# Four graph layers in one pipeline: the second pair of score matrices on two other PSUM banks

## The chip, the cores and the metric

The kernel runs on one core of a Trainium2 chip. Its metric is the device time of one execution in microseconds. Three runs took 2622.87, 2627.22 and 2623.06 us; the median is 2623.06 us.

## The reference, cut to what matters

64 graphs of 256 nodes with 256 features go through four layers, each followed by a residual sum and a layer norm. All graphs share the weights and one 256 x 256 adjacency matrix.

```python
x = layernorm(x + relu(softmax(mask(leaky((x@W1) @ (x@W2).T))) @ (x@W3)))      # layer 0
x = layernorm(x + elu(softmax(mask(leaky(s1[:, None] + s2[None, :]))) @ (x@W)))  # layer 1, s1 and s2: columns of x@W@a
x = layernorm(x + two_graph_layers_with_mlps(x))                                 # layer 2
q, k, v = (split_in_4_heads(x @ w.T + b) for w, b in (q, k, v weights))          # layer 3, heads of 64
x = layernorm(x + merge(softmax(mask(q @ k.T / 8)) @ v) @ wo.T + bo)
```

## The kernel before, in words

**Work and tiles.** One graph is one item t of a software pipeline. A matrix of 256 x 256 lies as two halves of 128 partitions. A product in full precision is made from two parts of each operand (hi and lo) in three passes, so 256 x 256 x 256 is 12 matmuls of 128 x 128 weights and 256 columns (`product3`, L288). PSUM has eight banks, and each step writes a fixed one.

**Order of the work.** The work on a graph is cut into steps, named by a letter and the layer (a step on several engines has the same name on each: `n2` on TensorE is a product, on ScalarE the copy of that product out of PSUM). Each engine has a written order of its steps, `ORDERS` (L8 to L14); `name:s` means that in iteration k the step is done for graph k - s. `run` (L21) goes through the order for k = 0, 1, 2, ...; so all layers of different graphs are at work in one iteration, and before iteration 7 or after 63 some steps are missing (fill and drain). Semaphores alone tie the engines together. Each engine does its steps strictly in its order, so a step that waits holds up all behind it; SP's order holds the DMA issues.

**The steps that the change and the prediction touch.**
- Layer 3 on TensorE: `q4` (bank 6), `k4` (bank 7) and `v4` (bank 6) are products. `s40` and `s42` (L498, L505, both through `scores`, L488 to L496) make the scores of heads 0 and 1, and of heads 2 and 3. A head has 64 features, so these matmuls use 64 rows of the array, two heads side by side, one in bank 7 and the other in bank 6. As both steps use these two banks, `s42` waits until VectorE has read heads 0 and 1, and the order has the products `w2` and `v2` between the two.
- VectorE reads the scores: `s40` to `s43`, one per head (L1080 to L1091), adds the mask and counts `nmx4`. ScalarE's `p40` to `p43` make the exponentials, VectorE's `p40` to `p43` the reciprocals, POOL's `d40` to `d43` and `p40` to `p43` the products with them, VectorE's `x40` and `x42` turn 32 x 32 blocks, SP's `o40`, `o42`, `i40`, `i42` send them through memory, and TensorE's `a4` multiplies them with v; `y4` is the last product.
- Layer 0: `g0`, `h0`, `s0` on TensorE all use bank 0, one behind the other (L348 to L359), and VectorE's `e0` reads the scores out of it. SP's `o0` and `i0` send the turned scores through memory, ScalarE's `t0` copies them in, and `a0` uses them. `o1`, `i1`, `t1` do the same for layer 1, `o3`, `i3`, `t3` for layer 2; `o5` and `i5` send the residual of layer 2 (`e3` waits for `o5`, whose source is the tile that `e3` writes).
- Bank 1 holds in turn `h1`, `f1`, `m2`, `f3` and `n2`. `f3` is two transposes that spread a column for layer 2's scores; ScalarE's `u3` makes the scores in the bank, VectorE's `e3` reads them and counts `nmax2`. `n2` is the second half of a product of layer 2, copied by ScalarE's `n2` (L639).
- `x0` is four transposes of layer 0's output on bank 2; `d2` sums columns on bank 5; `w2` and `v2` are products on banks 5 and 4 that VectorE's `v2` reads (tile `att`); `c2` writes banks 4 and 5 next.
- POOL's `n4` norms the final output, SP's `st` stores it, and VectorE's `y4` for the next graph waits for that store. `st4` and `ag4` are the statistics of the last norm.

A step that writes a bank waits until the step before it there has been read; `enter` (L342) keeps for each bank which semaphore tells that:

```python
def enter(b, leaves, n):
    if b in tenants:
        pe.wait_ge(S[tenants[b][0]], tenants[b][1])
    tenants[b] = (leaves, n)
```

Of the kernel before, what the change touches and what calls it, by code (L numbers as in the profile page):

```python
# [13 lines left out]
}  # L14
# [1262 lines left out]
```

## Time and profile before

| what | before |
|---|---|
| median of three runs | 2623.06 us |
| the profiled execution, its own time | 2623.28 us |
| its span, first to last instruction | 2621.5 us |
| TensorE busy, over the span | 2492.3 us (95%) |
| VectorE, ScalarE, POOL busy | 86%, 75%, 73% |
| matmuls | 21064 |
| chain that ended last | TensorE 88%, VectorE 5% |

"Busy" is time in which an engine has an instruction at work. TensorE's matmuls overlap: one takes about 0.28 us from start to end, and the next starts some 0.12 us behind it. A TensorE that is always busy can therefore still lose time, which is seen in the distances between starts. Times inside the profile run from the span's start.

### The profile page before, as it was taken

Reading aid. Unit: us, or ns where it says so; the run is one execution under the profiler, and the core shown is the slowest. Engines: PE = TensorE matmul, PEld = TensorE weight load, DVE = VectorE, ACT = ScalarE, POOL = GpSimd, SP = SyncE. Lnnn points to the kernel's source line nnn. Section 1 sums busy time; section 2 is a strip of 40 time slices with the busy share of each in tenths; the row PEclk is TensorE's granted clock in tenths of the full one; section 3 lists DMA queues with packets and bytes.
Section 4 is the critical chain, followed back from the end, with each engine's and each line's share of the span. In section 5 each row is a group of like instructions: output and inputs, shape, how many; then the busy total and the mean of one; then the engine's idle time right before and its main releaser. Section 6 shows DMA issues by size and latency. Waiting matters only on the chain.

```text
span 2621.5 us, 63997 instructions
## 1 busy us (share of the span) xinstructions
PE 2492.3 (95%) x21064; PEld 2379.1 (91%) x21064; DVE 2250.0 (86%) x6252; ACT 1967.4 (75%) x4737; POOL 1913.3 (73%) x2439
## 2 busy tenths in 40 slices
PE   5789999999999999999999999999999999999973
PEld 4789999999999999999999999999999999998862
DVE  3478899889999999998998999999889989998874
ACT  2468877887887788778878877887887788787642
POOL 2457777877787877778787777878777787777542
PEclk8899999999999999999999999999999999999986
DMA  4214444444444444444443444444444444443333
GB/s 142 66 52 125 131 141 128 128 138 129 134 125 145 127 126 141 130 137 125 143 129 123 137 135 133 128 139 130 131 128 142 128 127 139 129 137 108 103 101 89
DMA packets 317112, 329.63 MB, mean 126 GB/s; under 512 B 35312, under 2 KB 248688, under 8 KB 316784
## 3 DMA queue, kind: packets, MB, share of 16 engines
q1 hardware_dynamic: 316784, 325.54, 41.4%
q8 instruction: 172, 2.82, 0.5%
q14 instruction: 156, 1.28, 0.2%
HBM read 174.41 MB, written 150.99 MB: 124 GB/s over the span
## 4 chain that ended last, share of the span: by engine, by line
PE 88%; DVE 5%; DMA 2%; POOL 2%; ACT 1%; issue 1%; SPq 1%; POOLq 0%; DVEq 0%; ACTq 0%
PE ps L288 60%; PE ps L407 6%; PE ps L406 6%; PE ps L520 4%; PE ps L494 4%; PE ps L298 3%; PE ps L304 2%; PE ps L434 1%; POOL p L1210 1%; DMA scratch_pro<-act 1%; DVE p L1100 1%; SPq L245 0%; DMA scratch_o<-sco 0%; DVE o2T_lo L784 0%; DVE act L925 0%
## 5 line engine op out<-in xcount | busy, mean ns | idle before, releaser
L1210 POOL TENSOR_TENSOR p<-p,rd 128x512 f32<-128x512 f32 x256 | 342.6, 1348 | 5.5
L1135 POOL TENSOR_TENSOR proT_lo<-sco,proT_hi 128x512 fp32r<-128x512 f32 x128 | 166.1, 1297 | 163.9 <-ACT proT_hi L536 163.9
L1147 POOL TENSOR_SCALAR xn<-act,nmean,rstd 128x256 f32<-128x256 f32 x384 | 237.0, 626 | 47.7 <-DVE act L1051 35.4
L762 ACT ACTIVATE p<-p,nmx 128x256 f32<-128x256 f32 x512 | 252.8, 496 | 10.9 <-DVE nmx L1085 10.9
L549 ACT ACTIVATE sco<-sco,nmax 128x256 f32<-128x256 f32 x384 | 192.4, 502 | 43.1 <-DVE nmax L848 38.4
L1157 POOL TENSOR_TENSOR act<-act,x 128x512 f32<-128x512 f32 x64 | 83.2, 1300 | 167.9 <-ACT act L599 167.9
L1085 DVE CUSTOM_DVE_ANT_0 p<-ps,mask 128x256 f32<-128x256 f32 x512 | 188.3, 414 | 15.3 <-PE ps L494 13.8
L848 DVE CUSTOM_DVE_ANT_0 sco<-ps,mask 128x256 f32<-128x256 f32 x384 | 145.0, 415 | 53.7 <-ACT ps L539 39.4
L784 DVE TENSOR_TENSOR xnT_lo<-ps,xnT_hi 128x512 fp32r<-128x512 f32 x192 | 129.7, 676 | 61.7 <-ACT xnT_hi L536 61.7
L1142 POOL TENSOR_TENSOR rstd<-vare,mhalf 128x2 f32<-128x2 f32 x256 | 178.0, 695 | 0.0
L1100 DVE STREAM_TRANSPOSE p<-p 128x1024 f32<-128x1024 f32 x128 | 158.6, 1239 | 19.1 <-POOL p L1210 18.6
L288 PE MATMUL ps<-h_lo,proT_hi 128*128 128x256 f32 x512 | 154.0, 301 | 16.9 <-POOL proT_lo L1135 12.4
L697 ACT ACTIVATE o3T<-ps,b2m 128x256 f32<-128x256 f32 x128 | 53.8, 471 | 153.5 <-PE ps L288 153.5
L1135 POOL TENSOR_TENSOR o1Tp_lo<-o1T,o1Tp_hi 128x1024 fp32r<-128x1024 f32 x64 | 153.5, 2398 | 12.8 <-ACT o1Tp_hi L536 10.6
L288 PE MATMUL ps<-xnT_lo,w_mlp_hi 128*128 128x256 f32 x512 | 151.2, 295 | 9.0 <-DVE w_fc_lo L796 4.5
L406 PE MATMUL ps<-w_fc_lo,o1Tp_hi 128*128 128x258 f32 x512 | 151.1, 295 | 4.3 <-DVE hfc_lo L951 3.8
L288 PE MATMUL ps<-o2T_lo,w_mlp_hi 128*128 128x256 f32 x512 | 146.6, 286 | 9.0 <-DVE act L925 9.0
L288 PE MATMUL ps<-pfcp_lo,hfc_hi 128*128 128x256 f32 x512 | 150.3, 293 | 0.0
L520 PE MATMUL ps<-p4T,v 128*64 128x256 f32 x1024 | 128.7, 394 | 20.1 <-DMA p4T<-scratch 20.1
L1135 POOL TENSOR_TENSOR pfcp_lo<-pfcp,pfcp_hi 128x512 fp32r<-128x512 f32 x64 | 83.4, 1303 | 87.4 <-ACT pfcp_hi L536 87.4
L288 PE MATMUL ps<-h_hi,proT_lo 128*128 128x256 f32 x512 | 146.7, 286 | 0.0
L288 PE MATMUL ps<-h_hi,proT_hi 128*128 128x256 f32 x512 | 146.5, 286 | 0.0
(238 smaller groups left out, 12345.4 us busy)
## 6 DMA issues: line engine op xcount, KB each, us to landing
scratch<-p SPq DMA_DIRECT2D x128, 512.0 KB, 3.0
p4T<-scratch SPq DMA_DIRECT2D x512, 128.0 KB, 3.5
scratch_pro<-act SPq DMA_DIRECT2D x192, 256.0 KB, 2.3
sco<-scratch_pro SPq DMA_DIRECT2D x768, 64.0 KB, 1.9
x0Tp<-in_xT SPq DMA_DIRECT2D x64, 256.0 KB, 2.6
x<-in_x SPq DMA_DIRECT2D x64, 256.0 KB, 2.8
scratch_o<-sco SPq DMA_DIRECT2D x64, 256.0 KB, 2.1
o3r<-scratch_o SPq DMA_DIRECT2D x256, 64.0 KB, 2.4
```

The costliest lines, as they stand in the source:

```text
L288: ins = nc.tensor.matmul(dst(m), lhs[a][:, k, (off + m) * P:(off + m + 1) * P], rhs[b][:, k, :], start=(k == 0 and i == 0), stop=(k == kt ...
L406: nc.tensor.matmul(ps[:, 4, 0:C2], lhs, WP["fc"][b][:, k, 0:C2], start=(k == 0 and i == 0), stop=(k == HT - 1 and i == 2))
L407: ins = nc.tensor.matmul(ps[:, 5, 0:C], lhs, WP["fc"][b][:, k, C2:], start=(k == 0 and i == 0), stop=(k == HT - 1 and i == 2))
L520: ins = nc.tensor.matmul(bank[6][g * HD:(g + 1) * HD, c, :], v4[:, k, h * HD:(h + 1) * HD], p4Tv[:, c, g, k, :, :, :], start=(k == 0), sto ...
L549: ins = nc.scalar.activation(sco[i][:, :, m, :], sco[i][:, :, m, :], ACT.Exp, scale=-1.0, bias=nmax[i][:, m:m + 1], accum_out=den[i][:, m: ...
L762: ins = nc.scalar.activation(rows_, rows_, ACT.Exp, scale=-1.0, bias=nmx4[:, h, m:m + 1], accum_out=den4[:, h, m:m + 1])
L1085: ins = V.tensor_tensor_reduce(p4v[h // 2][:, h % 2, m, :, :, :].rearrange("p w b j -> p w (b j)"), bank[7 - h % 2][:, m, :].rearrange("p ...
L1100: V.transpose(p4[c][:, :, :], p4[c][:, :, :]).then_inc(S["p4x"], 1)
L1135: return G.tensor_tensor(lo, whole, hi.bitcast(fp32), ALU.subtract)
L1142: G.tensor_tensor(rstd[i][:, :], vare[i][:, :], mhalf[:, :], ALU.pow).then_inc(s_rs, 1)
L1147: ins = G.tensor_scalar(xn[:, m, :], y[:, m, :], nmean[i][:, m:m + 1], rstd[i][:, m:m + 1], ALU.add, ALU.mult)
L1210: G.tensor_tensor(rows_, rows_, rd4[:, h, :].unsqueeze(2).unsqueeze(3).broadcast_to([P, NT, QUADS, CT * QP]), ALU.mult).then_inc(S["p4n"], 1)
```

## The change

The scores of heads 2 and 3 go to banks 0 and 1 in place of 6 and 7, and `s42` stands directly behind `s40`. Bank 0's three steps of layer 0 now take part in the bookkeeping of `enter`. All five orders are new.

```diff
 ORDERS = {
-    "sp": "o42:8 i40:8 i42:8 lt:0 st:9 o1:3 i1:3 o5:6 o0:1 lx:1 i0:1 o3:6 i3:6 o40:7 i5:6",
-    "pe": "x0:2 d2:5 v4:7 n2:4 s40:7 w2:5 v2:5 s42:7 a1:3 h1:2 c2:4 g0:0 a0:1 a3:6 f1:2 r2:4 h0:0 m3:5 s0:0 x1:3 f2:4 a4:7 x3:6 m2:3 y4:7 h3:5 q4:6 k4:6 f3:5",
-    "ac": "g0:1 z2:6 a3:7 b3:7 a0:2 r2:5 u1:3 h0:1 m3:6 o3:6 s0:1 x1:4 p1:3 a4:8 x3:7 f2:5 p0:1 w2:5 x2:5 h3:6 m2:4 q4:7 l0:0 u3:6 k4:7 p3:6 t1:3 n2:4 o2:4 p40:7 x0:2 t0:1 p41:7 y2:5 p42:7 t3:6 h1:2 p43:7 a1:3 k2:5 c2:4",
-    "dv": "v2:5 p41:7 s42:7 s43:7 i2:5 n2:5 p42:7 h1:2 x40:7 p43:7 b1:3 i3:6 a1:3 j2:5 c2:4 g0:0 x42:7 c3:6 z2:5 b3:6 a3:6 st1:3 ag1:3 r3:6 h0:0 z3:6 st3:6 r2:4 ag3:6 st0:1 ag0:1 e1:2 o3:5 x1:3 f2:4 t1:2 a4:7 x3:6 e0:0 b2:4 y4:7 st4:7 h3:5 t0:0 ag4:7 q4:6 e3:5 k4:6 v4:6 i0:0 d2:4 q2:4 t3:5 s40:6 rb2:4 s41:6 x0:1 p40:6 i1:2",
-    "po": "n3:7 v0:2 n4:9 m3:6 n0:2 w2:5 k4:7 l0:0 t1:3 v4:8 m2:4 d40:7 t0:1 p40:7 d41:7 p41:7 t3:6 d42:7 d43:7 p42:7 p43:7 y1:3 a0:1 v1:3 n1:3 v3:6",
+    "sp": "i40:8 i42:8 lt:0 st:9 o1:3 o5:6 o0:1 i1:3 i0:1 i5:6 lx:1 o3:6 i3:6 o40:7 o42:7",
+    "pe": "q4:7 k4:7 f3:6 d2:5 v4:7 n2:4 x0:2 s40:7 s42:7 w2:5 v2:5 a1:3 h1:2 c2:4 g0:0 a0:1 a3:6 r2:4 h0:0 f1:2 m3:5 s0:0 f2:4 x1:3 a4:7 x3:6 m2:3 y4:7 h3:5",
+    "ac": "k2:6 c2:5 g0:1 z2:6 a3:7 b3:7 a0:2 h0:1 u1:3 r2:5 m3:6 o3:6 s0:1 x1:4 p1:3 a4:8 x3:7 f2:5 p0:1 w2:5 x2:5 h3:6 m2:4 q4:7 l0:0 u3:6 k4:7 t1:3 p3:6 t0:1 n2:4 o2:4 p40:7 x0:2 p41:7 p42:7 p43:7 a1:3 y2:5 t3:6 h1:2",
+    "dv": "b1:3 n2:5 ag4:8 h1:2 i2:5 a1:3 c2:4 j2:5 x42:7 g0:0 c3:6 z2:5 b3:6 a3:6 st1:3 r3:6 ag1:3 z3:6 h0:0 st3:6 r2:4 ag3:6 st0:1 o3:5 ag0:1 e1:2 f2:4 x1:3 e0:0 t1:2 a4:7 x3:6 b2:4 t0:0 y4:7 h3:5 q4:6 e3:5 k4:6 v4:6 i3:5 d2:4 t3:5 q2:4 rb2:4 s40:6 s41:6 s42:6 p40:6 x0:1 i0:0 s43:6 i1:2 p41:6 st4:7 p42:6 v2:4 p43:6 x40:6",
+    "po": "k4:8 w2:5 l0:0 t1:3 t0:1 m2:4 d40:7 p40:7 d41:7 p41:7 d42:7 p42:7 d43:7 p43:7 t3:6 v4:8 y1:3 a0:1 v1:3 n1:3 v3:6 n3:6 v0:1 m3:5 n4:8 n0:1",
 }
...
+    SCORE_BANKS = (7, 6, 0, 1)
...
             def g0(t):
                 pe.wait_ge(S["x0Tl"], t + 1)
-                wait(pe, S["nmax0"], t)
+                enter(0, "g0", t + 1)
                 product3(half_of(0), A0, x0Tp, CT, CT).then_inc(S["g0_mm"], 1)

             def h0_(t):
+                pe.wait_ge(S["x0Tl"], t + 1)
+                enter(0, "h0", t + 1)
+                product3(half_of(0), x0Tp, WP["W3"], CT, NT).then_inc(S["h0_mm"], 1)
+
+            def s0(t):
                 pe.wait_ge(S["g0"], t + 1)
-                product3(half_of(0), x0Tp, WP["W3"], CT, NT).then_inc(S["h0_mm"], 1)
-
-            def s0(t):
-                pe.wait_ge(S["h0"], t + 1)
+                enter(0, "nmax0", t + 1)
                 product3(half_of(0), gT, x0Tp, CT, NT).then_inc(S["s0_mm"], 1)
...
-                            ins = nc.tensor.matmul(bank[7 - g % 2][:, m, :], ...
+                            ins = nc.tensor.matmul(bank[SCORE_BANKS[g]][:, m, :], ...
...
             def s40(t):
                 pe.wait_ge(S["qT"], t + 1)
                 pe.wait_ge(S["kT"], t + 1)
-                enter(6, "nmx4", HEADS * t + 2)
-                enter(7, "nmx4", HEADS * t + 2)
+                enter(SCORE_BANKS[0], "nmx4", HEADS * t + 2)
+                enter(SCORE_BANKS[1], "nmx4", HEADS * t + 2)
                 scores(0)

             def s42(t):
                 pe.wait_ge(S["qT"], t + 1)
                 pe.wait_ge(S["kT"], t + 1)
-                enter(6, "nmx4", HEADS * t + 4)
-                enter(7, "nmx4", HEADS * t + 4)
+                enter(SCORE_BANKS[2], "nmx4", HEADS * t + 4)
+                enter(SCORE_BANKS[3], "nmx4", HEADS * t + 4)
                 scores(2)
...
-                        ins = V.tensor_tensor_reduce(..., bank[7 - h % 2][:, m, :]...
+                        ins = V.tensor_tensor_reduce(..., bank[SCORE_BANKS[h]][:, m, :]...
```

Read as a cycle, TensorE's order differs in four places: `x0` stands behind `n2` instead of ahead of `d2`, `s42` directly behind `s40`, `f1` behind `h0` instead of ahead of `r2`, and `f2` ahead of `x1`. A step at the end of the order with stage s and one at the start with stage s + 1 are the same place in the cycle (`q4:6` and `q4:7`).

## Rows read from the trace of the kernel before

**Rows 1.** Busy time by stretch (us, each engine busy and its instructions, granted clock, DMA).

```profile
315.20:2371.70 2056.50, 2054.49 (x17715) 1971.45 (x17714) 1869.89 (x5240) 1654.40 (x3996) 1620.15 (x2052) 1.00 0.44 132
```

**Rows 2.** TensorE in order of time around `s42` (start, length, what).

```profile
1235.91 0.28 PE L288 MATMUL ps<-pfcp_hi,hfc_hi 128*128 128x256 f32 x1
1236.12 0.39 PE L494 MATMUL ps<-kT_lo,qT_hi 64*128 64x256 f32 x2
...
1236.81 0.28 PE L494 MATMUL ps<-kT_hi,qT_hi 64*128 64x256 f32 x2
1237.03 0.39 PE L288 MATMUL ps<-h_lo,proT_hi 128*128 128x256 f32 x1
1237.25 0.28 PE L288 MATMUL ps<-h_hi,proT_lo 128*128 128x256 f32 x1
1237.37 0.28 PE L288 MATMUL ps<-h_hi,proT_hi 128*128 128x256 f32 x1
```

**Rows 3.** TensorE in order of time: `f3`, `x0`, and the first of `v4` and `n2`.

```profile
1228.25 0.38 PE L304 MATMUL ps<-ident,cols 128*128 128x128 f32 x2
1228.46 0.60 PE L298 MATMUL ps<-ident,xn 128*128 128x128 f32 x4
...
1229.37 0.28 PE L288 MATMUL ps<-w_wvT_lo,xnT_hi 128*128 128x256 f32 x1
...
1230.75 0.28 PE L288 MATMUL ps<-xnT_lo,w_mlp_hi 128*128 128x256 f32 x1
```

**Rows 4.** VectorE in order of time: `q4`, and the last read of `e3`.

```profile
1227.96 0.88 DVE L1066 SCALAR_TENSOR_TENSOR qT_lo<-ps,bq,qT_hi 128x256 fp32r<-128x256 f32 x2
...
1230.20 0.08 DVE L848 DVE_READ_ACCUMULATOR2_ANT nmax<- 128x1 f32 x1
```

**Rows 5.** A disturbed iteration in order of time: `e3` on VectorE, then TensorE's `n2`.

```profile
1383.47 0.42 DVE L848 CUSTOM_DVE_ANT_0 sco<-ps,mask 128x256 f32<-128x256 f32 x1 [2.59 <-DMA scratch_o<-sco]
...
1384.17 0.08 DVE L848 DVE_READ_ACCUMULATOR2_ANT nmax<- 128x1 f32 x1
...
1384.40 0.35 PE L288 MATMUL ps<-xnT_lo,w_mlp_hi 128*128 128x256 f32 x1 [1.43 <-DVE nmax L848]
1384.59 0.28 PE L288 MATMUL ps<-xnT_hi,w_mlp_lo 128*128 128x256 f32 x1
```

**Rows 6.** ScalarE in order of time: `p3` (first pass), `n2`, `t0`.

```profile
1230.32 0.51 ACT L549 ACTIVATE sco<-sco,nmax 128x256 f32<-128x256 f32 x1
...
1232.31 0.84 ACT L644 ACTIVATE o1T<-ps,w_b 128x256 f32<-128x256 f32 x2 [0.38 <-PE ps L288]
...
1235.61 0.62 ACT L536 ACTIVATE gT_hi<-sco 128x512 fp32r<-128x512 f32 x1
```

**Rows 7.** Costliest groups: VectorE's reading of the scores (busy, mean ns | idle before).

```profile
L1085 DVE CUSTOM_DVE_ANT_0 p<-ps,mask 128x256 f32<-128x256 f32 x512 | 188.3, 414 | 15.3 <-PE ps L494 13.8
```

**Rows 8.** VectorE's `v2`, then TensorE's `h1` and `c2`, in order of time.

```profile
1236.48 1.20 DVE L982 TENSOR_TENSOR att<-ps,rdb 128x1024 f32<-128x1024 f32 x1
...
1238.56 0.28 PE L288 MATMUL ps<-w_W__lo,xnT_hi 128*128 128x258 f32 x1
...
1240.00 0.29 PE L406 MATMUL ps<-w_fc_lo,o1Tp_hi 128*128 128x258 f32 x1
```

**Rows 9.** POOL's `m3`, then SP's `o1` and `i1`, in order of time.

```profile
1259.89 1.29 POOL L1135 TENSOR_TENSOR o3Tp_lo<-o3T,o3Tp_hi 128x512 fp32r<-128x512 f32 x1
...
1260.44 0.41 SPq L236 DMA_DIRECT2D scratch_pro<-act  x1
1262.80 1.74 SPq L245 DMA_DIRECT2D sco<-scratch_pro  x4
```

**Rows 10.** DMA issues (count, KB each, median us from issue to landing).

```profile
scratch_pro<-act SPq DMA_DIRECT2D x192, 256.0 KB, 2.3
sco<-scratch_pro SPq DMA_DIRECT2D x768, 64.0 KB, 1.9
```

**Rows 11.** TensorE in order of time: the last graph's `s42`, in the drain.

```profile
2592.14 0.39 PE L494 MATMUL ps<-kT_lo,qT_hi 64*128 64x256 f32 x2 [1.76 <-DVE nmx L1085]
```

More of the change, by code:

```diff
@@ L349, in g0 @@
                 pe.wait_ge(S["x0Tl"], t + 1)
-                wait(pe, S["nmax0"], t)
+                enter(0, "g0", t + 1)
                 product3(half_of(0), A0, x0Tp, CT, CT).then_inc(S["g0_mm"], 1)
             def h0_(t):
-                pe.wait_ge(S["g0"], t + 1)
+                pe.wait_ge(S["x0Tl"], t + 1)
+                enter(0, "h0", t + 1)
                 product3(half_of(0), x0Tp, WP["W3"], CT, NT).then_inc(S["h0_mm"], 1)
             def s0(t):
-                pe.wait_ge(S["h0"], t + 1)
+                pe.wait_ge(S["g0"], t + 1)
+                enter(0, "nmax0", t + 1)
                 product3(half_of(0), gT, x0Tp, CT, NT).then_inc(S["s0_mm"], 1)
@@ L493, in scores @@
                             rows_ = slice((g % 2) * HD, (g % 2) * HD + HD)
-                            ins = nc.tensor.matmul(bank[7 - g % 2][:, m, :], qT[a][rows_, g // 2, m * P:(m + 1) * P], by_quads(kT[b][rows_, g // 2, :]),
+                            ins = nc.tensor.matmul(bank[SCORE_BANKS[g]][:, m, :], qT[a][rows_, g // 2, m * P:(m + 1) * P], by_quads(kT[b][rows_, g // 2, :]),
                                                    start=(i == 0), stop=(i == 2))
@@ L1084, in step @@
                     for m in range(NT):
-                        ins = V.tensor_tensor_reduce(p4v[h // 2][:, h % 2, m, :, :, :].rearrange("p w b j -> p w (b j)"), bank[7 - h % 2][:, m, :].rearrange("p (w n) -> p w n", w=QUADS),
+                        ins = V.tensor_tensor_reduce(p4v[h // 2][:, h % 2, m, :, :, :].rearrange("p w b j -> p w (b j)"), bank[SCORE_BANKS[h]][:, m, :].rearrange("p (w n) -> p w n", w=QUADS),
                                                      mask3[:, m, :].rearrange("p (w n) -> p w n", w=QUADS),
```

## The prediction

> **What bounds the kernel now.** I read the busy time by stage first. From 315 to 2372 us TensorE is busy for 2054.49 of 2056.50 us at the full granted clock (1.00, that is 2.4 GHz), while VectorE stands at 91% [rows 1]. In 2056.50 us 17715 matmuls start, and one graph issues 328, so an iteration takes 328 x 2056.50 / 17715 = 38.1 us; the 64 graphs give 54 such iterations in this stretch, and about 57 with the few at its edges that are equally full. There a step helps only if it takes time from TensorE's own stream, and a wait of TensorE costs in full. Then I read TensorE's order of time, for places where matmuls are spaced wider than their work needs. A product's matmuls start 0.12 us apart. Around the second score step they don't: the last matmul before it starts at 1235.91, its first pair at 1236.12, its last pair at 1236.81, the next product at 1237.03 and that product's second matmul at 1237.25, its third at 1237.37 [rows 2]. So going from 128-row matmuls to 64-row ones and back opens gaps of about 0.21 us where 0.12 is usual, and the spacing behind each switch is wide once more. Fill and drain are the other 22% of the span.
>
> The profiled execution took 2623.28 us, 0.22 above the median of 2623.06 and 1.8 above its span of 2621.5; I make the sum against 2623.28 and let the 0.22 go.
>
> **The change part by part.** *One pair of switches goes.* s42 follows s40 directly, so both score steps share one entry and one exit. From 1235.91 to 1237.25 there are eight spacings (six pairs and two matmuls of the product), 1.34 us; at 0.12 each they would be 0.96 [rows 2]. Removed: 0.38 us per iteration, 57 x 0.38 = 21.7 us. The Trainium skill, "TensorE: Matmul & The Clock Gate", section "Single matmul latency", gives (398 + N)/2.4 ns for a matmul alone against about 262 cycles between streamed ones at N = 256; from that page I estimate 0.16 us for each drained switch, 0.33 for two, and 18.6 us in all. The row says a little more, and I keep the row.
>
> *x0 moves from ahead of d2 to behind n2.* Its four transposes cost four spacings of 0.108 in either place (f3's two take 1228.25 to 1228.46) [rows 3]: nothing by itself. It now stands at the switch into s40; that switch drains whatever is ahead of it, so I take 0, with 0.2 either way as the bound, the size of the gap itself [rows 2, 3].
>
> *But v4 and n2 come earlier.* With x0 gone from between f3 and d2, they would start 4 x 0.108 = 0.43 us sooner: v4 at 1228.94 instead of 1229.37, n2 at 1230.32 instead of 1230.75 [rows 3]. Both have to wait for a bank. v4 writes bank 6, which VectorE's q4 frees at 1227.96 + 0.88 = 1228.84; n2 writes bank 1, which f3's scores hold until the last read of VectorE's e3, at 1230.20 + 0.08 = 1230.28 [rows 4]. Both chains (q4 over ScalarE's copy, f3 over ScalarE's u3) hang on work ahead of x0 and don't move. What TensorE needs after such a release is seen in a disturbed iteration in which n2 did wait: release at 1384.17 + 0.08 = 1384.25, first matmul at 1384.40, the second only at 1384.59 [rows 5]; 0.15 us to the first start, and 0.19 where 0.12 is usual. So v4 could start at 1228.99, 0.05 late, which falls inside the next wait, and n2 at 1230.43, 0.11 late with 0.07 behind it: 0.18 us per iteration, 57 x 0.18 = 10.3 us given back. Bounds: 0, if the early weight load hides it, and 0.43, since nothing here comes later than it does today. Half of the gain from the switches goes here.
>
> *s42 on banks 0 and 1.* Bank 0 was read out long before (e0). Bank 1 is freed by ScalarE's copy of n2, one step of 0.84 us [rows 6]. n2's last matmul now ends at 1230.43 + 0.07 + 11 x 0.115 + 0.28 = 1232.05, so the copy can end at 1232.9 and s42 may start 0.15 later, at 1233.05; TensorE itself arrives there, with x0 (0.43) and s40 (0.2 + 0.82), at about 1233.2. That costs nothing if ScalarE is free at 1232.2. Its new order puts t1, p3 and t0 ahead of n2: t1 from about 1230.2, then two passes of 0.51 for p3 and 0.5 each for t1 and t0, whose rows overlap the next by 0.1 [rows 6]: free at 1232.2. I take 0, with 0.1 as the bound; what is beyond that is the second rival's. Behind s42, g0 (bank 0) waits for VectorE's s42 and h1 (bank 1) for its s43. VectorE does s40, s41, s42 back to back, each two passes of 0.41 that overlap, 0.7 together [rows 7], then p40, x0, s43: from 1233.5, s43 ends near 1237.2, and h1 is due at 1238.56 - 0.2 [rows 8], after w2, v2 and a1. Cost 0, cover about 1 us; without it the price would be what s43 is late.
>
> *VectorE's v2 moves behind s43, p41, st4 and p42.* It frees banks 4 and 5 for c2, which TensorE starts at 1240.00 and in future some 0.2 sooner. Today v2 runs from 1236.48 for 1.20 us [rows 8], with 2.3 us to spare; in the new order, behind s43 (1237.2) and st4 (about 0.7), I place it at about 1238.1 to 1239.3: 0.3 us to spare after the 0.15 of release. Cost 0, and this is the thinnest of VectorE's covers. Behind it stand ScalarE's y2 and VectorE's n2 and j2; the reciprocal, copy and statistics steps that change places (i0, i3, o3, ag1) are done well before anyone needs them: 0.
>
> *POOL and SP.* n4 moves behind m3 (1.29 us), so the store st, and o1 queued behind it on SP, leave about 1.3 us later: o1 at about 1261.7 instead of 1260.44 [rows 9]. o5 moves ahead of i1 and no longer waits with it; e3 waits for o5 (2.59 us in the disturbed iteration, most of which reached TensorE) [rows 5]: gain about 2 us over the run, bounds 0 and 3. i5's four DMAs and lx come elsewhere in the queue, o42 behind o40 as before, i40 and i42 still behind both: 0, since what they bring is used a good 4 us after it lands. i0 lands about 1.9 us after its last issue [rows 10]; it stands behind i1, and ScalarE's t0 comes at 1231.7 instead of 1235.61 [rows 6], so its cover shrinks to some 0.2 us (second rival). n4 and st keep y4 waiting for the store: y4 moves by up to 1 us, ahead of h3 on VectorE, which waits for ScalarE longer than that today: 0.
>
> *Ends.* In the drain s42 waits for bank 6 and 7: 1.76 us ahead of 2592.14 [rows 11], and the chain of waits ends through it. With its own banks it follows s40: about 2 us less (0 to 4). The fill I take as 0, with 3 us either way: same steps, same loads.
>
> Sum: -21.7 + 10.3 - 2 - 2 = -15.4, so 2623.3 - 15.4 = 2607.9; I say 2608.
>
> **The rivals.** *No new wait.* n2's release hides, and all of 0.38 stays: 57 x 0.38 + 4 = 25.7 us less, 2597.5. For it: the wait is only 0.11 us long. Against it: in the disturbed iteration the first start came 0.15 after the release, not at once [rows 5]. Chance 0.18.
>
> *Slower: layer 0's turned scores come late (i0 to t0).* Place: ScalarE's t0, with n2, o2, p40 behind it, so TensorE's s42 (bank 1) and VectorE's x0, s43, v2. i1 waits for o1 to land, 2.3 us after 1261.7, so its four issues of 1.74 us run from 1264.0 to 1265.7 and i0's from there to 1267.5 [rows 9, 10]; i0 has landed near 1269.4, which in the clock of the next iteration (37.9 later) is 1231.5, and t0's turn is at 1231.7. Each tenth of a us beyond 0.2 late is a tenth on TensorE. If i0 is 0.7 late, 0.5 + 0.18 - 0.38 = 0.3 us per iteration is lost, 17 us, less the 4 beside it: 2636. It decides from 0.4 late on. For it: SP's late store pushes the queue, and a chain from n4 over st, o1, i1, i0, t0, n2 to s42 closes on itself. Against it: all the DMA times used are full landing times. Chance 0.22.
>
> *Nothing left.* The n2 wait is 0.3 to 0.43 rather than 0.18, or the thin covers (c2, s42) take 0.1 to 0.2: 2618 to 2628. This holds the case that the saved switches are paid back by the switch out of x0. Chance 0.15.
>
> **How the numbers follow.** The forecast's case (2600 to 2616) has 0.45. A measurement here can tell about 0.2%, 5.2 us, from no change. Faster by more: the forecast and the first rival, 0.63, and a little of the third, so 0.64; slower 0.21; same 0.15. The range takes in the first rival with a few us of drain and part of the slow one: 2594 to 2632, leaving out about 0.07 below and 0.12 above. Faster cases alone would span 2594 to 2616.
>
> **What would show it.** Right: one gap of about 0.21 us into the score steps and one out of them per iteration, s42's first pair 0.12 behind s40's last; TensorE's n2 waiting for e3's read (DVE nmax) in nearly every iteration; an iteration 0.2 us shorter than now. Wrong: an iteration 0.38 us shorter (no wait at n2), or idle time of TensorE before s42 put down to ScalarE's o1T, before c2 to VectorE's att, or on ScalarE before t0 put down to the DMA into sco; or an iteration no shorter than now with TensorE's share below 99%.

## The result, and the profile after

The changed kernel takes 2702.47 us (median of five runs, 2700.82 to 2708.56); the kernel before takes 2623.06. The ratio is 1.031, 95% interval 1.0298 to 1.032: slower by 79 us, where 2608 was forecast and 2632 was the range's upper end. The profiled execution took 2701.05 us, its span is 2699.2.

First the stretch that answers to [rows 1] (busy time by stretch: us, each engine busy and its instructions, granted clock, DMA).

```profile
315.00:2420.00 2105.00, 2046.06 (x17554) 1955.22 (x17551) 1890.51 (x5196) 1639.71 (x3971) 1581.07 (x2033) 1.00 0.43 128
```

An iteration is now 328 x 2105.00 / 17554 = 39.33 us, where 38.08 was worked out from [rows 1] in the same way: 1.25 us more, and 57 x 1.25 = 71 us. TensorE stands still for 59 us of this stretch instead of 2. The rest is in the fill: VectorE's `y4` runs for the first time at 243.0 us instead of 234.7 (last fences of this section), 8 us. Together that is the 79.

What TensorE waits for (in all, times, longest):

```profile
PE ps L289 <- DVE act L928: 51.5, 50, 4.2
...
PE ps L289 <- DVE xn L1114: 14.2, 13, 1.4
PE ps L497 <- ACT o1T L647: 8.7, 12, 1.4
```

The same lines of before are `PE ps L288 <- DVE act L925: 13.4, 6`, and none for the other two. (L289 is a product, L928 VectorE's `a1` and `a3`, L1114 its `y4`, L497 the scores; before, these lines are numbered lower by 1 or 3.) One iteration in order of time, TensorE alone:

```profile
1232.35 0.35 PE L289 MATMUL ps<-xnT_lo,w_mlp_hi 128*128 128x256 f32 x1
1232.54 0.28 PE L289 MATMUL ps<-xnT_hi,w_mlp_lo 128*128 128x256 f32 x1
...
1233.84 0.60 PE L299 MATMUL ps<-ident,xn 128*128 128x128 f32 x4
1234.37 0.38 PE L497 MATMUL ps<-kT_lo,qT_hi 64*128 64x256 f32 x2
...
1236.21 0.28 PE L289 MATMUL ps<-pfcp_hi,hfc_lo 128*128 128x256 f32 x1
...
1253.16 0.38 PE L305 MATMUL ps<-ident,cols 128*128 128x128 f32 x2
1254.49 0.36 PE L289 MATMUL ps<-o2T_lo,w_mlp_hi 128*128 128x256 f32 x1 [0.95 <-DVE act L928]
```

The switches: `x0`'s last transpose starts at 1233.84 + 3 x 0.108 = 1234.16, and the product's second matmul at 1236.21, 2.05 us for both score steps with their one entry and exit. Before, one step took 1.34 us over the same marks [rows 2], so two took 2.68, in 16 spacings; the 2.05 hold 14, so two of 0.12 are taken off: 2.44. Saved: 0.39 us, as forecast. But at the end of the list `m3` starts at 1254.49. It was due some 0.13 us behind `f1`'s start (1253.16), as `d2` starts 0.14 us behind `f3`, the same two transposes, in this iteration (1230.16 and 1230.30). It lost 1.2 us, and the releaser is VectorE's `a3`.

VectorE and POOL in the same iteration (`x40`, `n2`, `i2`, `j2`, `a3` on VectorE; `p42`, `p43`, `t3`, `v4`'s first instruction and `y1` on POOL), in order of time, one answer for each engine:

```profile
1241.21 1.22 DVE L1103 STREAM_TRANSPOSE p<-p 128x1024 f32<-128x1024 f32 x1
...
1242.66 1.53 DVE L990 TENSOR_SCALAR ex<-ex 128x1024 f32<-128x1024 f32 x1
...
1244.92 1.52 DVE L994 SCALAR_TENSOR_TENSOR att<-att,o1T 128x1024 f32<-128x1024 f32 x1
...
1247.81 1.87 DVE L999 TENSOR_TENSOR att<-ex,att 128x1024 f32<-128x1024 f32 x1
...
1253.47 0.87 DVE L928 SCALAR_TENSOR_TENSOR act<-ps,rden,act 128x256 f32<-128x256 f32 x2
```

```profile
1241.26 1.04 POOL L1213 TENSOR_TENSOR p<-p,rd 128x512 f32<-128x512 f32 x1
...
1242.53 1.11 POOL L1213 TENSOR_TENSOR p<-p,rd 128x512 f32<-128x512 f32 x1
1243.61 1.75 POOL L1138 TENSOR_TENSOR proT_lo<-sco,proT_hi 128x512 fp32r<-128x512 f32 x1
1245.32 1.17 POOL L1142 TENSOR_TENSOR vare<-mv,eps 128x2 f32<-128x2 f32 x1
...
1247.31 1.29 POOL L1171 TENSOR_TENSOR act<-act,xn 128x512 f32<-128x512 f32 x1
```

And the kernel before, VectorE's `i2`, `n2`, `j2`, `a3`, then POOL's `d41`, `p41`, and `p42` with `p43`, then TensorE's `m3`:

```profile
1239.04 1.22 DVE L991 SCALAR_TENSOR_TENSOR att<-att,o1T 128x1024 f32<-128x1024 f32 x1
1240.17 0.69 DVE L987 TENSOR_SCALAR ex<-ex 128x1024 f32<-128x1024 f32 x1
...
1244.50 1.30 DVE L996 TENSOR_TENSOR att<-ex,att 128x1024 f32<-128x1024 f32 x1
...
1250.25 0.88 DVE L925 SCALAR_TENSOR_TENSOR act<-ps,rden,act 128x256 f32<-128x256 f32 x2
...
1239.07 1.24 POOL L1203 TENSOR_TENSOR rd<-some,den 128x2 f32<-128x2 f32 x1
1240.39 1.37 POOL L1210 TENSOR_TENSOR p<-p,rd 128x512 f32<-128x512 f32 x1
...
1243.68 3.02 POOL L1210 TENSOR_TENSOR p<-p,rd 128x512 f32<-128x512 f32 x2
...
1251.64 0.28 PE L288 MATMUL ps<-o2T_lo,w_mlp_hi 128*128 128x256 f32 x1
```

Where one of VectorE's `i2`, `n2` and `j2` and a POOL step overlap, one of the two is long (`x40`, also on SBUF tiles, is not held and holds nothing). Before, POOL paid: `d41` took 1.24 us instead of 0.2, and `p42` with `p43` 3.02 instead of about 2.05. After, VectorE pays: `n2` 1.53 instead of 0.69 (POOL's `p43` had begun 0.13 us ahead of it), `i2` 1.52 instead of 1.22, `j2` 1.87 instead of 1.30, 1.7 us in all; POOL pays for some of it as well (`t3` 1.75 instead of 1.30, `v4`'s first instruction 1.17 instead of 0.2). The slack was small: before, `a3` ended at 1251.13 and `m3` started at 1251.64; with 0.15 us for the release, 0.36 us.

The first `y4` after (with what VectorE stood idle for), then before:

```profile
L1114 DVE TENSOR_TENSOR xn<-ps,xn x64: 646/692/693, 243.0 to 2692.6; 128x512 f32<-128x512 f32 x64
...
  POOL xn L1201: 27.0, 47
```

```profile
L1111 DVE TENSOR_TENSOR xn<-ps,xn x64: 691/692/694, 234.7 to 2614.9; 128x512 f32<-128x512 f32 x64
```

`y4` now waits in 47 of 64 iterations for POOL's `k4` (L1201), which the new order does a whole iteration later (`k4:8` for `k4:7`).

About 4 of the fill's 8 us can be seen in the first `h1`, which waits for `x0`. ScalarE's new order puts `t0` ahead of `x0`, so the copy of `x0` stands behind `t0`'s wait for its DMA. ScalarE's `t0` and TensorE's first `h1` after, then `h1` before:

```profile
51.60 0.63 ACT L539 ACTIVATE gT_hi<-sco 128x512 fp32r<-128x512 f32 x1 [5.51 <-DMA sco<-scratch_pro]
...
53.59 0.55 PE L289 MATMUL ps<-w_W__lo,xnT_hi 128*128 128x258 f32 x1 [8.59 <-DVE xnT_lo L787]
...
49.52 0.56 PE L288 MATMUL ps<-w_W__lo,xnT_hi 128*128 128x258 f32 x1 [4.20 <-DVE xnT_lo L784]
```

### The profile page after: what moved, and what is told of

It reads as the page before. It is cut to its first block, busy times and chain, and to the rows that moved or that the text cites. A ratio compares the mean times of both kernels' runs of the same rounds, so it can differ in the third digit from the quotient of the medians.

```text
span 2699.2 us, 64125 instructions
## 1 busy us (share of the span) xinstructions
PE 2500.6 (93%) x21064; PEld 2378.3 (88%) x21064; DVE 2296.4 (85%) x6252; ACT 1964.8 (73%) x4737; POOL 1888.2 (70%) x2439
## 4 chain that ended last, share of the span: by engine, by line
PE 39%; DVE 27%; issue 9%; POOL 8%; ACT 5%; DMA 5%; SPq 2%; DVEq 0%; POOLq 0%; ACTq 0%
PE ps L289 28%; DVE att L999 3%; POOL xn L1150 3%; PE ps L523 3%; DVE act L928 3%; DVE att L994 3%; PE ps L299 2%; DVE o2T_lo L787 2%; DVE p L1103 2%; PE ps L497 2%; DVE att L985 2%; POOL rstd L1145 2%; DVE p L1088 2%; DMA out<-xn 2%; ACT act L732 2%
## 5 line engine op out<-in xcount | busy, mean ns | idle before, releaser
L1213 POOL TENSOR_TENSOR p<-p,rd 128x512 f32<-128x512 f32 x256 | 275.8, 1077 | 20.0
L1138 POOL TENSOR_TENSOR proT_lo<-sco,proT_hi 128x512 fp32r<-128x512 f32 x128 | 201.4, 1573 | 113.8 <-ACT proT_hi L539 113.8
L1142 POOL TENSOR_TENSOR vare<-mv,eps 128x2 f32<-128x2 f32 x256 | 117.6, 459 | 125.0 <-DVE mv L868 124.8
L289 PE MATMUL ps<-o2T_lo,w_mlp_hi 128*128 128x256 f32 x512 | 150.5, 294 | 49.1 <-DVE act L928 49.0
L1145 POOL TENSOR_TENSOR rstd<-vare,mhalf 128x2 f32<-128x2 f32 x256 | 192.7, 753 | 0.0
L857 DVE STREAM_TRANSPOSE act<-sco 128x512 f32<-128x512 f32 x192 | 133.5, 695 | 55.2 <-POOL xn L1150 50.8
L289 PE MATMUL ps<-h_lo,proT_hi 128*128 128x256 f32 x512 | 148.5, 290 | 23.6 <-POOL proT_lo L1138 21.1
L539 ACT ACTIVATE h_hi<-ps 128x512 fp32r<-128x512 f32 x192 | 114.0, 594 | 68.0 <-PE ps L289 68.0
L289 PE MATMUL ps<-xnT_lo,w_mlp_hi 128*128 128x256 f32 x512 | 154.7, 302 | 9.2 <-DVE w_fc_lo L799 4.4
L1138 POOL TENSOR_TENSOR x0Tp_lo<-x0Tp,x0Tp_hi 128x512 fp32r<-128x512 f32 x64 | 82.9, 1295 | 108.9 <-ACT x0Tp_hi L539 108.9
L289 PE MATMUL ps<-pfcp_lo,hfc_hi 128*128 128x256 f32 x512 | 150.1, 293 | 0.0
L289 PEld LDWEIGHTS ps<-o2T_lo,w_mlp_hi 128*128 128x128 f32 x512 | 97.5, 190 | 59.7 <-issue 59.7
```

The source lines that it names most:

```text
L289: ins = nc.tensor.matmul(dst(m), lhs[a][:, k, (off + m) * P:(off + m + 1) * P], rhs[b][:, k, :], start=(k == 0 and i == 0), stop=(k == kt ...
L857: return V.transpose(flat(act[i]).rearrange("p (w c j) -> p w c j", w=QUADS, j=QP), blocks)
L1138: return G.tensor_tensor(lo, whole, hi.bitcast(fp32), ALU.subtract)
L1145: G.tensor_tensor(rstd[i][:, :], vare[i][:, :], mhalf[:, :], ALU.pow).then_inc(s_rs, 1)
L1213: G.tensor_tensor(rows_, rows_, rd4[:, h, :].unsqueeze(2).unsqueeze(3).broadcast_to([P, NT, QUADS, CT * QP]), ALU.mult).then_inc(S["p4n"], 1)
```

## The experiments

"Meeting" below is the theory that VectorE's `n2`, `i2` and `j2` are held by POOL's steps beside them. The expectations count time within an iteration from the first matmul of `q4`. Runs 4, 5, 8, 9 and 10 have the five orders of before, but for the edits shown, with the change's bookkeeping of bank 0; the others but 7 start from the kernel after. A run's "median iteration" is taken over the 48 graphs from the ninth on, from one `q4` to the next: 38.01 us before, 39.19 after.

**1. POOL's `k4` an iteration earlier.**

```diff
-    "po": "k4:8 w2:5 l0:0 ...
+    "po": "w2:5 k4:7 l0:0 ...
```

> The changed kernel with one step of POOL's order back where it was: k4 (adds the output bias to xn2) behind w2 at stage 7 in place of the first place at stage 8. Theory 'port' (VectorE's steps n2, i2, j2 over SBUF meet POOL's and take longer; so a3 leaves bank 3 late and TensorE's m3 waits): only y4's wait for k4 and TensorE's k4 behind it go, some 14 us, and m3 still waits about 1 us in nearly every iteration: 2680 to 2702 us. Rival 'k4' (the step that stands a whole iteration later holds up y4 and all behind it): the loss goes, 2625 us or less.

Measured: 2691.18 us, ratio to before 1.0262 (1.0239 to 1.0285). `k4` costs some 11 us (the four times of this kernel lie 15 us apart, 2685.38 to 2700.04); most of TensorE's wait for `a3` stays (44.0 us, 40 times).

**2. POOL's `p43` cut to 2 of 64 columns.**

```diff
+                    n = 2 if h == 3 else CT * QP
-                    G.tensor_tensor(rows_, rows_, ...
+                    G.tensor_tensor(rows_[:, :, :, 0:n], rows_[:, :, :, 0:n], ...
```

> The changed kernel with POOL's step p43 cut to 2 of its 64 columns per block (the normalization of the fourth head is left out for the rest), so that POOL is done with the probabilities about 1 us sooner, ahead of VectorE's n2. Theory 'port': n2 falls from 1.5 to 0.7 us, a3 comes 0.8 us sooner, m3's wait falls from 1.2 to about 0.4 us: 2650 to 2672 us. Rival 'order' (v2 behind s43, st4 and p42, and the new places of VectorE's steps make a3 late whatever POOL does): n2 may get shorter, but a3 and the time stay, 2695 us or more.

Measured: 2675.27 us, ratio 1.0198 (1.0183 to 1.0213), 27 us less for one shorter POOL step, 3 us above the expected range. (The kernel leaves out most of the fourth head's normalization.) VectorE's `n2` has a median of 0.70 us in place of 1.53; TensorE's wait for `a3` falls from 51.5 to 19.5 us.

**3. `m3` on bank 7.** This asks whether the bank alone is to blame: `m3` then doesn't wait for `a3`.

```diff
-                enter(3, "o3T", t + 1)
-                product3(half_of(3), WP["mlp2"], ...
+                enter(7, "o3T", t + 1)
+                product3(half_of(7), WP["mlp2"], ...
```

> The changed kernel with TensorE's m3 and ScalarE's read of it on bank 7 in place of bank 3. If m3 waits for bank 3 (read last by VectorE's a3, elu): m3's wait goes, and f2 now waits some 0.7 us for VectorE's r2, which is as late as a3: 2665 to 2685 us. If it is the operand o2T (VectorE's z2) that comes late: no change, 2697 to 2708 us.

Measured: 2700.6 us, ratio 1.0293 (1.0276 to 1.031): nothing gained. What TensorE waits for:

```profile
PE ps L289 <- DVE h_lo L787: 39.9, 52, 1.5
```

`m3` is in time, and the next step, `s0`, waits for VectorE's `h0` instead. The time lies in the range of the rival (`o2T` late), but that is not its cause, since `m3` no longer waits at all. So it is not one bank: VectorE's whole chain is late.

**4. The switch alone: before, with `s42` behind `s40`.** Heads 2 and 3 on banks 3 and 0, the reads and exponentials moved up with them, POOL's order untouched.

```diff
-    "pe": "... s40:7 w2:5 v2:5 s42:7 a1:3 ...
+    "pe": "... s40:7 s42:7 w2:5 v2:5 a1:3 ...
-    "ac": "... p41:7 y2:5 p42:7 t3:6 ...
+    "ac": "... p41:7 p42:7 y2:5 t3:6 ...
-    "dv": "v2:5 p41:7 s42:7 s43:7 i2:5 ... s41:6 x0:1 p40:6 i1:2"
+    "dv": "v2:5 p41:7 i2:5 ... s41:6 s42:6 x0:1 p40:6 i1:2 s43:6"
+    SCORE_BANKS = (7, 6, 3, 0)
```

> The kernel before with s42 directly behind s40 and little else: heads 2 and 3 on banks 3 and 0 (free at that time), VectorE's s42 moved into its idle time ahead of x0 and s43 ahead of v2, ScalarE's p42 ahead of y2. All other orders as before. Theory 'switches' (each pair of changes between 128-row and 64-row matmuls costs TensorE 0.38 us): an iteration of 37.63 us in place of 38.01, 2598 to 2606 us. Rival: the spacing is no loss, or the new place of s42 turns it into waits (a1 for bank 3, m3 for a3): 2615 us or more.

Measured: 2701.45 us, ratio 1.03 (1.0284 to 1.0316), as slow as the whole change. VectorE's `i2` and `n2`, then POOL's `d41`, `p41`, `t3`, each in order of time:

```profile
1205.40 1.99 DVE L994 SCALAR_TENSOR_TENSOR att<-att,o1T 128x1024 f32<-128x1024 f32 x1 [1.06 <-ACT ex L684]
1207.32 1.78 DVE L990 TENSOR_SCALAR ex<-ex 128x1024 f32<-128x1024 f32 x1
...
1205.00 0.19 POOL L1206 TENSOR_TENSOR rd<-some,den 128x2 f32<-128x2 f32 x1
1205.27 1.04 POOL L1213 TENSOR_TENSOR p<-p,rd 128x512 f32<-128x512 f32 x1
1206.27 2.28 POOL L1138 TENSOR_TENSOR proT_lo<-sco,proT_hi 128x512 fp32r<-128x512 f32 x1
```

The two engines take turns, each for a whole instruction: `p41` begins 0.13 us ahead of `i2`, which is held until `p41` ends (1206.3); `t3` is held until `i2` ends (1207.4), `n2` until `t3` ends (1208.6). VectorE also waits 1.06 us for ScalarE's `y2`, which now stands behind `p42`, but `i2` starts only 0.47 us later than before (medians); with `i2` and `n2` held, `a1` is 2.0 us later, and TensorE's `a3` waits for it, 0.94 us in the median iteration.

**5. The switch with `v2` and `y2` left where they were.** As 4, but only the read of head 2 moves up.

```diff
-    "dv": "v2:5 p41:7 s42:7 s43:7 i2:5 n2:5 ... s41:6 x0:1 ...
+    "dv": "v2:5 p41:7 s43:7 i2:5 n2:5 ... s41:6 s42:6 x0:1 ...
+    SCORE_BANKS = (7, 6, 3, 0)
```

> The kernel before with s42 behind s40 (heads 2 and 3 on banks 3 and 0), as in the run with the saved switch alone, but VectorE's v2 and ScalarE's y2 stay where they were: only VectorE's read of head 2 moves, into the 0.7 us in which VectorE waited ahead of x0. Theory 'meeting' (the time is lost where VectorE's steps on two SBUF tiles, i2, n2 and j2, run beside POOL's and are held): i2 and n2 keep their places against POOL's p41 and t3, VectorE's a1 is done in time for TensorE, and the saved switch stays: 0.2 to 0.38 us per iteration, 2601 to 2612 us. Rival 'the pair of score steps or its banks costs': about 2700 us as in the two other kernels that have it, at least 2660.

Measured: 2631.38 us, ratio 1.0032 (1.0021 to 1.0043). The rival falls: the pair and its banks cost no 70 us. The forecast of 2601 to 2612 misses too. `s42` ahead of `w2` and `v2` makes these products, which VectorE's `v2` waits for, 0.8 us later in TensorE's order; so `i2` comes about 0.26 us later, POOL's `d41` slips in ahead of it, and the long `p41` is next in line. VectorE's `i2` and `n2`, then POOL's `d41` and `p41`:

```profile
1206.31 1.23 DVE L994 SCALAR_TENSOR_TENSOR att<-att,o1T 128x1024 f32<-128x1024 f32 x1 [0.38 <-ACT ex L684]
1207.45 1.53 DVE L990 TENSOR_SCALAR ex<-ex 128x1024 f32<-128x1024 f32 x1
...
1206.10 0.21 POOL L1206 TENSOR_TENSOR rd<-some,den 128x2 f32<-128x2 f32 x1
1206.39 2.04 POOL L1213 TENSOR_TENSOR p<-p,rd 128x512 f32<-128x512 f32 x1
```

**6. After, with POOL's `p43` and `y1` cut and `k4` earlier.** `y1` works on 2 columns (the rest of layer 1's residual sum is left out), the other edits as in 1 and 2.

```diff
-                G.tensor_tensor(act[1][:, :, :], act[1][:, :, :], xn0[t % 2][:, :, :], ALU.add)
+                G.tensor_tensor(act[1][:, :, 0:2], act[1][:, :, 0:2], xn0[t % 2][:, :, 0:2], ALU.add)
```

> The kernel after with three edits on POOL alone: p43 works on 2 of 64 columns (the fourth head's normalization is left out for the others), y1 on 2 of 256 columns (layer 1's residual sum is left out for the others), and k4 stands an iteration earlier. TensorE and VectorE have every instruction that they had. Theory 'meeting': n2 falls from 1.53 to 0.70 us and j2 from 1.87 to about 1.15, VectorE's a3 ends near 25.6 in place of 27.04, TensorE's m3 no longer waits, y4 is not late for bank 7; what stays is the wait of n2 (0.2 us) and of h0 or s0 up to 0.2: 2605 to 2635 us. Rival 'order' (the new order of VectorE is too long a chain whatever POOL does): 2660 to 2680, little below the run with the short p43.

Measured: 2633.08 us, ratio 1.0035 (1.0021 to 1.0048). 69 of the 79 us are back with three edits on POOL and none on TensorE or VectorE. The medians of `n2` and `j2` are 0.70 and 1.21 us; `i2` stays at 1.50.

**7. Before, with POOL's order of after.**

```diff
-    "po": "... t1:3 v4:8 m2:4 d40:7 t0:1 p40:7 d41:7 p41:7 t3:6 d42:7 d43:7 p42:7 p43:7 y1:3 ...
+    "po": "... t1:3 t0:1 m2:4 d40:7 p40:7 d41:7 p41:7 d42:7 p42:7 d43:7 p43:7 t3:6 v4:8 y1:3 ...
```

> The kernel before with POOL's order of after as its one edit (t0 behind t1, v4 and t3 behind p43, y1 behind them; k4 keeps its stage). Nothing moves on TensorE, VectorE or ScalarE. Theory 'meeting': POOL's p41, p42 and p43 now start ahead of i2, n2 and j2 instead of behind them, so that VectorE is held for 0.4 to 0.9 us in one or two of these steps, a1 or a3 is late for TensorE's a3 or m3: 2640 to 2700 us. Rival 'POOL has slack' (it is busy 73%, so its order is free): 2618 to 2628 us.

Measured: 2923.13 us, ratio 1.1132 (1.1114 to 1.115). Neither theory gave this. POOL's `t0` in order of time, and behind it what TensorE's `a3` waits for in all:

```profile
1289.66 1.28 POOL L1135 TENSOR_TENSOR gT_lo<-sco,gT_hi 128x512 fp32r<-128x512 f32 x1 [3.00 <-ACT gT_hi L536]
```

```profile
PE ps L288 <- POOL proT_lo L1135: 202.4, 64, 8.4
```

POOL's order goes with ScalarE's: `t0` ahead of `m2` is free only where ScalarE does its `t0` early. Here POOL stands still for 3 us, `t3` comes that much later, and TensorE waits in every iteration. That wait is 3.2 us of some 5 per iteration. Part of the rest is the clock: behind the wait TensorE's matmuls start 0.21 us apart for a while instead of 0.12, and the granted clock from 315 to 2500 us is 0.95 in the mean, where it was 1.00 before: TensorE runs at the lower of its two levels, 1.2 GHz, for a part of that time. The run says little on the meetings (`i2` is held, 2.02 us), but it shows that POOL's `t3` has no room for 3 us, though POOL is busy for only 73% of the kernel before.

**8. Kernel 5 with one step of 0.07 us moved.** VectorE's reciprocal `p41`, which POOL's `d41` waits for, goes behind `i2`.

```diff
-    "dv": "v2:5 p41:7 s43:7 i2:5 n2:5 p42:7 ...
+    "dv": "v2:5 s43:7 i2:5 p41:7 n2:5 p42:7 ...
```

> The kernel of the switch with v2 kept, with one step of VectorE of 0.07 us moved: the reciprocal p41, on which POOL's d41 and then its p41 wait, stands behind i2 instead of ahead of s43. There POOL's d41 came 0.2 us ahead of i2, so that POOL's long p41 was the next in line and VectorE's n2 took 1.53 us; here d41 (0.2 us) is to be next in line. Theory 'meeting': n2 takes 0.7 us again, VectorE's x40 starts near 16.8 us behind q4 of TensorE in place of 17.1, c2 and a3 end some 0.3 us earlier, and TensorE's waits at r2 (0.16) and m3 (0.12) go: an iteration of 37.65 to 37.85 instead of 38.07, 2602 to 2618 us, 13 to 29 less than the kernel it is made from. Rival 'VectorE's order has no room for the earlier score steps': no change, 2626 to 2636 us.

Measured: 2627.68 us, ratio 1.0025 (1.0016 to 1.0034). `i2` and `n2`, then `d41`:

```profile
1205.44 1.22 DVE L994 SCALAR_TENSOR_TENSOR att<-att,o1T 128x1024 f32<-128x1024 f32 x1 [0.44 <-ACT ex L684]
...
1206.65 0.67 DVE L990 TENSOR_SCALAR ex<-ex 128x1024 f32<-128x1024 f32 x1
...
1206.82 0.56 POOL L1206 TENSOR_TENSOR rd<-some,den 128x2 f32<-128x2 f32 x1 [1.55 <-DVE den L1097]
```

`n2` is at 0.67 us, as expected; the time falls by 3.7 us only, not 13 to 29. POOL waited 1.55 us for the reciprocal, so `x40` still waits for `p41`, and TensorE keeps short waits: by the medians `r2` starts 0.15 us behind the matmul ahead of it where it was 0.03 before, `m3` 0.24 where it was 0.11, and `m3`'s second matmul 0.20 behind its first where it was 0.12. That is about 0.3 of the saved 0.38 us; the median iteration is 37.90 us, 0.11 less than before, and that is lost in some long waits (5 iterations over 0.5 us, before 2) and a fill 3 us longer in this run.

**9. Kernel 8 with `x0` behind `n2`**, as the change has it.

```diff
-    "pe": "x0:2 d2:5 v4:7 n2:4 s40:7 ...
+    "pe": "d2:5 v4:7 n2:4 x0:2 s40:7 ...
```

> The kernel with p41 behind i2, with TensorE's x0 moved from ahead of d2 to behind n2 as the change has it. This measures the wait that the prediction put at 0.18 us per iteration: n2 comes 0.43 us earlier and finds bank 1 still in the hands of e3. 'As forecast': 10 us more than the kernel it is made from (8 to 15). Rival 'the early weight load hides it': within 4 us of it. Rival 'all 0.43 us is lost': 24 us more.

Measured: 2642.23 us, ratio 1.0088 (1.0075 to 1.0102), 14.5 us more than kernel 8: 14.5 / 57 = 0.26 us per iteration, where the prediction had 0.18. The median iteration goes from 37.90 to 38.16. `v4` is 0.05 us late, as the prediction had it, but its second matmul comes 0.19 behind its first as well, and that term is not in the prediction's sum.

**10. Kernel 8 with `n2` ahead of `i2`.**

```diff
-    "dv": "v2:5 s43:7 i2:5 p41:7 n2:5 p42:7 ...
+    "dv": "v2:5 s43:7 n2:5 p41:7 i2:5 p42:7 ...
```

> The kernel with p41 behind i2, with VectorE's two steps around it exchanged: n2, p41, i2 in place of i2, p41, n2. n2 (0.7 us) then runs while POOL has nothing to do, and POOL's d41 becomes ready while i2 runs, as in the kernel before, so that it waits for i2 (0.2 us of work behind it) and POOL's p41 runs while VectorE reads PSUM. Theory 'meeting': x40 about 0.2 us earlier than 16.88 behind q4, the waits of r2, h0 and m3 (0.25 us together) nearly gone, an iteration of 37.65 to 37.8 us where the kernel it is made from has 37.89: 2614 to 2624 us. Rival: no change, 2624 to 2632 us.

Measured: 2626.09 us, ratio 1.0012 (1.0003 to 1.0022). No gain over kernel 8 that can be told: `d41` now waits out `i2`, and `p41` ends where it did.

**11. After, with `j2` ahead of `c2`.** One exchange on VectorE, all work in place.

```diff
-    "dv": "... a1:3 c2:4 j2:5 x42:7 ...
+    "dv": "... a1:3 j2:5 c2:4 x42:7 ...
```

> The kernel after with one exchange on VectorE: j2 ahead of c2, as in the kernel before. Nothing is left out. VectorE's a1 releases POOL's y1; in after c2 (which reads PSUM) stands between a1 and j2, so y1 begins first and j2 takes 1.87 us. Theory 'meeting': j2 begins before y1 and takes 1.2 to 1.3 us, y1 takes over 2 us in its place; c2 is then late for TensorE's r2 by up to 0.3 us, but a3 ends 0.6 us earlier and m3 waits that much less: 2655 to 2685 us. Rival 'what y1 loses, another step of VectorE pays' or 'c2 late for r2 costs as much': 2695 us and more.

Measured: 2655.64 us, ratio 1.0131 (1.0115 to 1.0147): 47 us less than after. `j2` and `y1` over the run (shortest/median/longest ns), this kernel, then after:

```profile
L999 DVE TENSOR_TENSOR att<-ex,att x64: 1203/1210/1875, 146.9 to 2567.1; 128x1024 f32<-128x1024 f32 x64
...
L1171 POOL TENSOR_TENSOR act<-act,xn x64: 1277/2202/2289, 83.1 to 2497.1; 128x512 f32<-128x512 f32 x64
```

```profile
L999 DVE TENSOR_TENSOR att<-ex,att x64: 1206/1869/2125, 147.5 to 2613.5; 128x1024 f32<-128x1024 f32 x64
...
L1171 POOL TENSOR_TENSOR act<-act,xn x64: 1275/1294/1735, 84.4 to 2543.9; 128x512 f32<-128x512 f32 x64
```

The meeting of `j2` is still there, but the price has changed sides: POOL's `y1` is 0.9 us longer, VectorE's `j2` 0.66 us shorter, and only VectorE's counts. `n2` and `i2` stay at 1.52 us.

**12. After mended by order alone**: `j2` ahead of `c2`, `k4` earlier, VectorE's reciprocal `p43` behind `n2`.

```diff
-    "dv": "b1:3 n2:5 ag4:8 ... v2:4 p43:6 x40:6"
+    "dv": "b1:3 n2:5 p43:7 ag4:8 ... v2:4 x40:6"
```

> The kernel after with three edits that only order steps: j2 ahead of c2, POOL's k4 an iteration earlier, and VectorE's reciprocal p43 (which POOL's d43 and p43 wait for) behind n2, so that POOL's p43 no longer runs beside n2. Nothing is left out. Theory 'meeting': n2 0.7 us in place of 1.53, j2 1.2 to 1.3 in place of 1.87, i2 perhaps 0.3 us longer as p43 and t3 now come later; a3 ends near 25.8 us behind q4, m3 waits 0.1 to 0.4, y4 is in time: 2625 to 2660 us. Rival 'the meetings only move on' (p43 and t3 hold i2 and j2 for as much): 2675 us and more.

Measured: 2652.31 us, ratio 1.0124 (1.0102 to 1.0145). `n2` is at 0.68 us, but `i2` is at 1.72 and `j2` at 1.53 (medians), not at the 1.2 to 1.3 expected of `j2`: some of the meeting has moved on, to where TensorE's `m3` no longer waits for it. The median iteration is 37.97 us, but 18 of the 48 are 0.6 to 2 us longer. In such a one, in order of time: SP's store `st`, `o1`, `i1` (with `i0`), ScalarE's `t1` (`t0` and `n2` follow it), TensorE's `s42`:

```profile
1047.64 0.40 SPq L230 DMA_DIRECT2D out<-xn  x1
1048.13 0.41 SPq L237 DMA_DIRECT2D scratch_pro<-act  x1
...
1052.50 3.64 SPq L246 DMA_DIRECT2D sco<-scratch_pro  x8
...
1055.77 0.63 ACT L539 ACTIVATE proT_hi<-sco 128x512 fp32r<-128x512 f32 x1 [1.06 <-DMA sco<-scratch_pro]
...
1059.20 0.39 PE L497 MATMUL ps<-kT_lo,qT_hi 64*128 64x256 f32 x2 [1.29 <-ACT o1T L647]
```

**13 and 14. POOL's `n4` ahead of `m3`**, as before: on kernel 12, and on after alone.

```diff
-    "po": "... v0:1 m3:5 n4:8 n0:1"
+    "po": "... v0:1 n4:8 m3:5 n0:1"
```

> The mended kernel of after (j2 ahead of c2, k4 earlier, p43 behind n2) with POOL's n4 ahead of m3, as before. What stays in the mended kernel is a lost 1.2 us in about one iteration in three: TensorE's s42 waits for ScalarE's n2, ScalarE stood still at t1 or t0 for the DMA into sco, and on SP o1 stood behind the store st, which waits for n4. Theory 'late store' (the prediction's second rival, as a smaller part): n4 1.3 us earlier, so st, o1, i1 and i0 too; the waits at s42 and those of y4 for the store go: 15 to 25 us less, 2625 to 2640 us. Rival 'the DMA's own spread': 2648 to 2656 us, no change.

> The kernel after with that one exchange on POOL, n4 ahead of m3. Theory 'meeting is the main cause, late store a minor one that hides behind it': 2685 to 2702 us, since VectorE is late for m3 all the same. Rival 'late store is the main cause': 2660 us and less.

Measured: 2633.97 us on kernel 12, ratio 1.0041 (1.0025 to 1.0056), 18 us less; 2690.86 on after, ratio 1.0259 (1.0245 to 1.0273), 12 us less. The late store is a real part and not the main one. Kernel 13 does all of the work and differs from after in order alone; 68.5 of the 79.4 us are back. By the count of [rows 1] its iteration is 38.07 us, as long as before (38.08): the saved pair of switches just pays for the waits of `v4` and `n2` and a few others. The 11 us that are left are fill, the first `y4` at 245.9 us instead of 234.7.

**15. Kernel 13 with banks 3 and 0 and `x0` ahead of `d2`.**

```diff
-    "pe": "q4:7 k4:7 f3:6 d2:5 v4:7 n2:4 x0:2 s40:7 ...
+    "pe": "q4:7 k4:7 f3:6 x0:2 d2:5 v4:7 n2:4 s40:7 ...
-    SCORE_BANKS = (7, 6, 0, 1)
+    SCORE_BANKS = (7, 6, 3, 0)
```

> The mended kernel with n4 first, with heads 2 and 3 on banks 3 and 0 and x0 ahead of d2: TensorE's n2 no longer comes early for e3, and s42 no longer waits for ScalarE's n2. If the new wait of n2 costs the 0.26 us per iteration that the run with x0 moved showed, and the waits named so far are all there is, an iteration is 37.65 to 37.7 us: 2605 to 2622 us. Rival 'another wait takes their place' (c2 for r2, a3 for m3 0.2 us earlier than VectorE can): 2622 to 2640 us.

Measured: 2639.27 us, ratio 1.0058 (1.0045 to 1.007): the rival. With the wait of `n2` gone, TensorE is at `r2` earlier than VectorE's `c2`, and waits there, 0.31 us in the median iteration. No run was faster than the kernel before.

## Why the prediction was wrong

**What bounds the kernel: half right.** TensorE was the only engine without idle time, but the work of VectorE and POOL that it waits for next came hardly any earlier. `m3` had 0.36 us on `a3` before, and what TensorE gains beyond that it waits for. In runs 3, 4, 8 and 15 it is such a wait, at `a3`, `m3`, `s0` or `r2`, that takes the saving back.

**One pair of switches: right**, 0.39 us against 0.38. The estimate from the Trainium skill, 0.33, is somewhat short. Its 262 cycles stand on the same page, "TensorE: Matmul & The Clock Gate", in the section "Back-to-back issue gap", for an isolated matmul and not for a stream; here a product's matmuls start 0.11 to 0.12 us apart.

**`v4` and `n2` earlier: right in kind, short in size.** In the iteration shown `n2`'s first matmul comes 0.15 us behind the end of `e3`'s read and the next 0.19 behind it (1232.35, 1232.54), as in [rows 5]; run 9 prices the move at 14.5 us against 10.3. `v4`'s second matmul comes 0.19 us behind its first too (1230.90, 1231.09); the sum let `v4`'s lateness fall inside `n2`'s wait and had no term for that.

**"VectorE's `v2` moves ... Cost 0", "`n2` and `j2` ... 0": the step that failed.** `v2` itself was in time: `c2` starts without a wait. But behind it `n2`, `i2` and `j2` came beside other POOL steps, and took 1.7 us more. The prediction asked only when each VectorE step was needed, with its duration of before; it didn't ask what POOL does beside it, though in the very iteration of [rows 8] POOL's `d41`, 0.2 us of work, took 1.24. Nor did it list bank 3 (`a3` to `m3`) among the covers. Runs 2, 6 and 11 show it: one shorter POOL step gives back 27 us, two of them with `k4` 69, one exchange on VectorE 47. The shorter steps also bring POOL's own results earlier; in run 11 POOL's `y1` takes longer, nothing is left out, and the time falls all the same.

**POOL and SP: two terms missed.** `k4`, an iteration later, was not seen; "`y4` moves by up to 1 us ... 0" cost 11 us (run 1). `n4` behind `m3` was seen, and the second rival described what followed, `o1` behind `st`, then `i1`, `i0`, `t0`, `n2`, `s42`, almost in these steps (it shows at `t1` first); but it is 12 to 18 us (runs 13 and 14), in some iterations only. The rival's slower result came mostly from elsewhere. `o5` ahead of `i1`, a gain of about 2 us in the forecast, fits: TensorE's waits for `e3`'s read behind the fill, 1.8 us before, are gone.

**Ends.** The fill, "0, with 3 us either way", is 8 us longer. ScalarE's `t0` ahead of `x0` accounts for some 4 of them by the rows above; no run tries it alone, and the rest stays open (in runs 5, 8, 9 and 10, with ScalarE's order of before, the first `y4` comes at 235.1 to 241.0 us, so some of it is spread). The drain is right in kind: `s42`'s waits there are gone, and from the last `q4` to the end it takes 37.2 us instead of 38.2, 1 us less where about 2 was forecast.

The parts don't add up one by one: run 1 gives 11, run 2 27, run 11 47, run 14 12, which is more than 79. We take it that one wait stands behind another.
